# Layer norm scalars of a macaron Mamba block: the per-row chains computed on ACT instead of POOL

## The edit

The norm chains leave POOL. ACT computes them with its own activations: Copy for the mean and the shift, Ln with an epsilon bias and then Exp with scale -0.5 for the inverse root, Identity for the gain; the second norm does its two roots in one Exp and its two shifts in one Copy. ACT now waits itself for DVE's moments and residual sums, at the slots where POOL did or one later, and the semaphores between POOL and ACT for these values go. Per tile, 15 small POOL instructions are replaced by 14 ACT instructions. The functions Ln and Exp belong to the same table set that the kernel keeps loaded outside the Silu places.

```diff
-            def inverse_root(f, steps, t, first, scale, eps, out):
-
-                wait(pool, f.pool, t * steps + first - 1)
-                pool.tensor_scalar(f.ve[:, :], f.var, scale, eps, ALU.mult, ALU.add).then_inc(f.pool, 1)
-                pool.wait_ge(f.pool, t * steps + first)
-                pool.tensor_tensor(out[:, :], f.ve[:, :], minus_half[:, :], ALU.pow).then_inc(f.pool, 1)
-
-            def shift(f, t):
-
-                wait(pool, f.pool, t * FFN_POOL + RSTD)
-                pool.tensor_scalar(f.shift[:, :], f.mean, f.rstd[:, 0:1], f.mean_sign, ALU.mult, ALU.mult)\
-                    .then_inc(f.pool, 1)
+            pool.wait_ge(pool_consts, 5)
...
-                j = tile_starting(m, X_RSTD, PRE_STEP)
-                if j is not None:
-                    t = nb * TILES + j
-                    pool.wait_ge(pre.dve, t * PRE_DVE + MOMENTS)
-                    inverse_root(pre, FFN_POOL, t, VAR_EPS, pre.var_scale, LN_EPS, pre.rstd)
-                    shift(pre, t)
...
-                j = tile_starting(m, X_RES, PRE_STEP)
-                if j is not None:
-                    t = nb * TILES + j
-                    pool.wait_ge(mid.dve, t * MID_DVE + RESIDUAL2)
-                    pool.tensor_scalar(mid.minus_mean[:, :], mid.total[:, :], -1.0 / DM, None, ALU.mult)\
-                        .then_inc(mid.pool, 1)
-                j = tile_starting(m, X_RSTD2, PRE_STEP)
-                if j is not None:
-                    t = nb * TILES + j
-                    base = t * MID_POOL
-                    pool.wait_ge(mid.act, t * MID_ACT + SQUARED2)
-                    inverse_root(mid, MID_POOL, t, VAR_EPS2, 1.0 / DM, LN_EPS, mid.rstd)
-
-                    inverse_root(mid, MID_POOL, t, VAR_RMS, (1.0 + RMS_EPS) / DM, RMS_EPS * LN_EPS, mid.rrms)
-                    pool.wait_ge(mid.pool, base + RSTD_RMS)
-                    pool.tensor_tensor(mid.shift[:, :], mid.minus_mean[:, :], mid.rstd[:, :], ALU.mult)\
-                        .then_inc(mid.pool, 1)
-                    pool.tensor_tensor(mid.shift_rms[:, :], mid.minus_mean[:, :], mid.rrms[:, :], ALU.mult)\
-                        .then_inc(mid.pool, 1)
-                    pool.tensor_scalar(mid.gain[:, :], mid.rstd[:, :], 1.0, None, ALU.add).then_inc(mid.pool, 1)
...
-                j = tile_starting(m, Y_RES, POST_STEP)
-                if j is not None:
-                    t = pb * TILES + j
-                    pool.wait_ge(post.dve, t * POST_DVE + POST_RESIDUAL)
-                    wait(pool, post.squared, t)
-                    wait(pool, post.pool, (t - 1) * FFN_POOL + SHIFTED)
-                    pool.tensor_scalar(post.mean, post.total[:, :], -1.0 / DM, None, ALU.mult).then_inc(post.mean_made, 1)
-                j = tile_starting(m, Y_RSTD, POST_STEP)
-                if j is not None:
-                    t = pb * TILES + j
-                    pool.wait_ge(post.squared, t + 1)
-                    inverse_root(post, FFN_POOL, t, VAR_EPS, post.var_scale, LN_EPS, post.rstd)
-                    shift(post, t)
...
+                act.wait_ge(f.act, (t + 1) * (PRE_SHIFT if f is pre else POST_SHIFT))
                 act.activation(f.l[:, :], x[:, :], ACT.Identity, scale=f.rstd[:, :], bias=f.shift[:, :])\
                     .then_inc(f.normed, 1)
+
+            def pre_norm(t):
+
+                base = t * PRE_SHIFT
+                act.wait_ge(pre.dve, t * PRE_DVE + MOMENTS)
+                act.activation(pre.minus_mean[:, :], pre.mv[:, 0:1], ACT.Copy, scale=-1.0).then_inc(pre.act, 1)
+                act.activation(pre.ln_var[:, :], pre.mv[:, 1:2], ACT.Ln, bias=ln_eps[:, :]).then_inc(pre.act, 1)
+                act.wait_ge(pre.act, base + PRE_LN)
+                act.activation(pre.rstd[:, :], pre.ln_var[:, :], ACT.Exp, scale=-0.5).then_inc(pre.act, 1)
+                act.wait_ge(pre.act, base + PRE_ROOT)
+                act.activation(pre.shift[:, :], pre.minus_mean[:, :], ACT.Copy, scale=pre.rstd[:, :]).then_inc(pre.act, 1)
+
+            def post_squares(t, x):
+
+                base = t * POST_SHIFT
+                act.wait_ge(post.dve, t * POST_DVE + POST_RESIDUAL)
+                act.activation(post.minus_mean[:, :], post.total[:, :], ACT.Copy, scale=-1.0 / DM).then_inc(post.act, 1)
+                act.wait_ge(post.act, base + POST_MEAN)
+                wait(act, post.trans, t)
+                act.activation(post.l[:, :], x[:, :], ACT.Square, bias=post.minus_mean[:, :],
+                               accum_out=post.squares[:, :]).then_inc(post.act, 1)
+
+            def post_norm(t):
+
+                base = t * POST_SHIFT
+                act.wait_ge(post.act, base + POST_SQUARES)
+                act.activation(post.ln_var[:, :], post.squares[:, :], ACT.Ln, scale=1.0 / DM, bias=ln_eps[:, :])\
+                    .then_inc(post.act, 1)
+                act.wait_ge(post.act, base + POST_LN)
+                act.activation(post.rstd[:, :], post.ln_var[:, :], ACT.Exp, scale=-0.5).then_inc(post.act, 1)
+                act.wait_ge(post.act, base + POST_ROOT)
+                act.activation(post.shift[:, :], post.minus_mean[:, :], ACT.Copy, scale=post.rstd[:, :])\
+                    .then_inc(post.act, 1)
+
+            def mid_squares(nb, t):
+
+                base = t * MID_ACT
+                act.wait_ge(mid.dve, t * MID_DVE + RESIDUAL2)
+                act.activation(mid.minus_mean[:, :], mid.total[:, :], ACT.Copy, scale=-1.0 / DM).then_inc(mid.act, 1)
+                act.wait_ge(mid.act, base + MEAN2)
+                wait(act, trans2, t)
+                wait(act, conv_dve, nb * CH * CONV_STEPS)
+                act.activation(mid.xn[:, :], mid.x[:, :], ACT.Square, bias=mid.minus_mean[:, :],
+                               accum_out=mid.squares[:, :]).then_inc(mid.act, 1)
+
+            def mid_norm(t):
+
+                base = t * MID_ACT
+                act.wait_ge(mid.act, base + SQUARES2)
+                act.activation(mid.ln_vars[:, 0:1], mid.squares[:, :], ACT.Ln, scale=1.0 / DM, bias=ln_eps[:, :])\
+                    .then_inc(mid.act, 1)
+                act.activation(mid.ln_vars[:, 1:2], mid.squares[:, :], ACT.Ln, scale=(1.0 + RMS_EPS) / DM,
+                               bias=ln_rms_eps[:, :]).then_inc(mid.act, 1)
+                act.wait_ge(mid.act, base + LN_RMS)
+                act.activation(mid.roots[:, :], mid.ln_vars[:, :], ACT.Exp, scale=-0.5).then_inc(mid.act, 1)
+                act.wait_ge(mid.act, base + ROOTS2)
+                act.activation(mid.shifts[:, :], mid.roots[:, :], ACT.Copy, scale=mid.minus_mean[:, :])\
+                    .then_inc(mid.act, 1)
+                act.activation(mid.gain[:, :], mid.roots[:, 0:1], ACT.Identity, bias=1.0).then_inc(mid.act, 1)
...
+                j = tile_starting(m, X_RSTD, PRE_STEP)
+                if j is not None:
+                    pre_norm(nb * TILES + j)
...
                 j = tile_starting(m, X_SQUARE, PRE_STEP)
                 if j is not None:
+                    mid_squares(nb, nb * TILES + j)
+                j = tile_starting(m, X_NORM2, PRE_STEP)
+                if j is not None:
                     t = nb * TILES + j
-                    act.wait_ge(mid.pool, t * MID_POOL + MINUS_MEAN)
-                    wait(act, trans2, t)
-                    wait(act, conv_dve, nb * CH * CONV_STEPS)
-                    act.activation(mid.xn[:, :], mid.x[:, :], ACT.Square, bias=mid.minus_mean[:, :],
-                                   accum_out=mid.var).then_inc(mid.act, 1)
-                j = tile_starting(m, X_NORM2, PRE_STEP)
-                if j is not None:
-                    t = nb * TILES + j
-                    act.wait_ge(mid.pool, t * MID_POOL + GAIN)
+                    mid_norm(t)
+                    act.wait_ge(mid.act, t * MID_ACT + GAIN2)
                     wait(act, skip_stored, t * 16)
                     wait(act, pre.pool, (t + (j < TILES - 1)) * FFN_POOL + ROUNDED)
                     act.activation(pre.l[:, :], mid.x[:, :], ACT.Identity, scale=mid.gain[:, :],
-                                   bias=mid.shift[:, :]).then_inc(mid.act, 1)
-                    act.activation(mid.xn[:, :], mid.x[:, :], ACT.Identity, scale=mid.rrms[:, :],
-                                   bias=mid.shift_rms[:, :]).then_inc(mid.act, 1)
+                                   bias=mid.shifts[:, 0:1]).then_inc(mid.act, 1)
+                    act.activation(mid.xn[:, :], mid.x[:, :], ACT.Identity, scale=mid.roots[:, 1:2],
+                                   bias=mid.shifts[:, 1:2]).then_inc(mid.act, 1)
...
                     if j is not None:
                         t = (b - 1) * TILES + j
-                        act.wait_ge(post.mean_made, t + 1)
-                        wait(act, post.trans, t)
-                        act.activation(post.l[:, :], post.x[j % 2][:, :], ACT.Square, bias=post.mean,
-                                       accum_out=post.var).then_inc(post.squared, 1)
```

(54 more changed lines are left out.)

## The program it belongs to

```python
def _layernorm(x, axis=-1, eps=1e-05):
    m = jnp.mean(x, axis=axis, keepdims=True)
    v = jnp.var(x, axis=axis, keepdims=True)
    return (x - m) / jnp.sqrt(v + eps)
# ffn:   both operands rounded to an FP6 grid with one scale per 32 values, then x @ w.T + bias
# mamba: rmsnorm, x @ W_in, causal convolution of 4 taps, silu, x @ W_x, softplus for dt,
#        the scan h = a * h + bx over 2048 steps for 16 states of 1024 channels,
#        y = sum(h * c), gate with silu(z), y @ W_out, residual
x = L0_attn_x                                    # (4, 2048, 512) float32
x = x + 0.5 * _L0_ffn_ref(_layernorm(x), weight, bias)
x = x + _L0_attn_ref(_layernorm(x), ...)
x = x + 0.5 * _L0_ffn_ref(_layernorm(x), weight, bias)
```

## The kernel as it stood

| engine | busy us | share of the span | instructions |
|---|---|---|---|
| DVE | 4195.7 | 89% | 3437 |
| POOL | 3859.3 | 82% | 3610 |
| PE | 3854.4 | 82% | 8720 |
| ACT | 2936.9 | 62% | 5845 |

### Its profile

The page is one execution under the profiler, slowest core; times in us unless marked ns, Lnnn a source line. Parts: engine busy times, 40 slices in busy tenths (PEclk is TensorE's granted clock), DMA queues, the critical chain, the costliest instruction groups (busy, mean ns, idle before and its releaser), DMA issues. The chain is left out here.

```text
span 4701.1 us, 37298 instructions
## 1 busy us (share of the span) xinstructions
PE 3854.4 (82%) x8720; PEld 1621.9 (34%) x8720; DVE 4195.7 (89%) x3437; ACT 2936.9 (62%) x5845; POOL 3859.3 (82%) x3610
## 2 busy tenths in 40 slices
PE   5677897979879797887979889797887979789766
PEld 2232333424333333333434333343333334333322
DVE  2599898999989899898999989899898999989993
ACT  2566666666666666666666666666666666666651
POOL 2488888988888888888888888888988889888793
PEclk7898998999989899998989999899998989899888
DMA  2302012120301213012121301212021121201200
GB/s 65 110 25 102 23 39 94 43 102 27 104 29 41 95 36 104 28 59 76 37 99 32 108 21 41 95 39 102 30 80 54 41 95 36 104 23 37 83 14 14
DMA packets 126155, 279.91 MB, mean 60 GB/s; under 512 B 23392, under 2 KB 23392, under 8 KB 125936
## 3 DMA queue, kind: packets, MB, share of 16 engines
q1 hardware_dynamic: 125936, 277.54, 17.6%
HBM read 242.85 MB, written 34.64 MB: 59 GB/s over the span
## 5 line engine op out<-in xcount | busy, mean ns | idle before, releaser
L519 POOL TENSOR_TENSOR bx<-u,b_all 128x1024 f32<-128x1024 f32 x1024 | 2409.7, 2356 | 402.0 <-DVE hs L1125 374.1
L1125 DVE TENSOR_TENSOR_SCAN hs<-hs,bx 128x1024 f32<-128x1024 f32 x1024 | 2344.4, 2289 | 204.1 <-POOL bx L519 179.3
L856 PE MATMUL ys<-prod,ident 128*128 128x512 f32 x3584 | 1756.8, 627 | 332.8 <-DVE prod L1102 251.1
L665 ACT ACTIVATE hs<-dt,neg_a 128x512 f32<-128x512 f32 x2048 | 1331.9, 682 | 33.0
L1102 DVE TENSOR_TENSOR prod<-hs,c_all 128x1024 f32<-128x1024 f32 x1024 | 1244.9, 1216 | 22.7 <-issue 7.8
L856 PEld LDWEIGHTS ys<-prod,ident 128*128 128x128 f32 x3584 | 681.3, 197 | 1293.3 <-issue 757.5
L661 ACT ACTIVATE states<-hs 128x2 f32<-128x2 f32 x1022 | 173.1, 169 | 1194.4 <-DVE prod L1102 1190.4
L816 PE MATMUL xb<-xnT,w_in 128*128 128x512 f32 x1024 | 464.7, 597 | 3.9 <-ACT zs L739 2.1
L816 PE MATMUL pre_bank<-xnT,w_in 128*128 128x512 f32 x1024 | 465.2, 597 | 3.0 <-ACT zs L739 2.9
L816 PE MATMUL post_bank<-w_out,zs 128*128 128x512 f32 x1024 | 460.1, 592 | 4.0 <-issue 1.6
L816 PE MATMUL pre_bank<-ffn_wT,pre_qT 128*128 128x512 f32 x512 | 320.9, 785 | 172.6 <-ACT xnT L718 170.9
(11 more groups left out here) (117 smaller groups left out, 3625.7 us busy)
## 6 DMA issues: line engine op xcount, KB each, us to landing
w_in<-in_L_attn_W_in SPq DMA_DIRECT2D x256, 256.0 KB, 2.6
b_all<-params_d SPq DMA_DIRECT2D x128, 512.0 KB, 7.1
c_all<-params_d SPq DMA_DIRECT2D x128, 512.0 KB, 7.0
pre_x<-in_L_attn_x SPq DMA_DIRECT2D x64, 256.0 KB, 2.9
skip_d<-pre_l SPq DMA_DIRECT2D x64, 256.0 KB, 2.0
post_x<-skip_d SPq DMA_DIRECT2D x64, 256.0 KB, 2.7
out_dram<-post_x SPq DMA_DIRECT2D x64, 256.0 KB, 2.1
dt_raw<-params_d SPq DMA_DIRECT2D x16, 256.0 KB, 3.5
```

Source lines behind the costliest of these rows:

```text
L519: pool.tensor_tensor(bx[:, (m + 1) % 2, :, :], u[:, k % 2, :].rearrange("p (o t) -> p o t", o=1).to_broadcast((P, 2, BT)), b_all[:, 2 * q: ...
L665: act.activation(hs[:, n % RING, h, :], dt[:, k % 2, :], ACT.Exp, scale=neg_a[:, k, 2 * q + h:2 * q + h + 1]).then_inc(decay_ready, 1)
L856: ins = pe.matmul(ys[:, :], ident[:, :], prod[:, pair % PRODS, h, :], start=i + h == 0, stop=i + h == PAIRS)
L1125: dve.tensor_tensor_scan(hs[:, m % RING, :, :].rearrange("p h t -> p (h t)"), hs[:, m % RING, :, :].rearrange("p h t -> p (h t)"), bx[:, m ...
```

## On the chip

New time over old: 0.9600, so faster.

The changed kernel takes 4510.35 us, the median of four runs (4509.36 to 4512.92), against 4698.36 us for the kernel before on the same chip. The ratio is 0.9600 with a 95% interval of 0.9583 to 0.9617: 188 us less. The forecast was 4560 us with a range of 4500 to 4660.

What follows compares the result with a forecast made beforehand. DVE was taken to bound the kernel; of 225.5 us of its waits for POOL, about 175 go and some 35 come back, 140 us less, giving 4560 us, 8 times in 10 between 4500 and 4660.

Steps and rivals of the forecast that it cites:

- the waits for POOL: DVE's largest idle time: 179.3 us before the scan and 46.2 us before the reciprocal of post_s, together 225.5 us.
- How much of the wait would go: Of DVE's 225.5 us of waits for POOL, about 175 us were expected to go.
- one tile: Without POOL's 2.14 us stall and second norm's chain, bx comes 4.5 us earlier, more than DVE's 4.03 us wait.
- other waits: DVE's waits after chains of about 1 us shrink only in part, or turn into waits for PE or ACT.
- What ACT pays: ACT takes on 896 instructions, 170 us, perhaps 200 with gaps; the extra 11 us a block fit.
- The price of 190 ns: Time taken for each one-column activation on ACT, 14 a tile, giving 170 us for 896.
- What comes back: Some 35 us return as DVE's waits for late decays, convolution input or PE's banks.
- The credit that paid for nothing: ACT's own wait for mid_gain, 107.6 us, goes and is set against ACT's new work.
- The way to a slower kernel: In-order ACT makes decays 2 to 4 us late in several slots a tile: 16 us a block, about 4730 us; slower 0.09.

## Afterwards

### Why the prediction was right, and where its sizes were off

**The main cause.** The gain of 188 us comes from the second norm's chain leaving POOL's in-order stream. With that chain's waits and operations put back on POOL on tiles that nobody reads, everything else as changed, the kernel took 4721.47 us instead of 4510.35; with the change made for the second norm alone it took 4511.62. The other two norms' chains, put back on POOL alone in the same way, cost 24 us.

**What bounds the kernel.** The forecast said that DVE sets the pace and that the waits for POOL are its largest idle time: 179.3 us before the scan, 46.2 us before the reciprocal. That held. DVE's busy time stayed (4195.7 and 4190.0 us), and the two waits fell to 13.6 and 2.2 us.

**How much of the wait would go: 175 us forecast, 209.7 measured.** The forecast time was 4560 us, 140 below the kernel before; the measured 4510.35 lies only 10 us inside the lower end of the range. This is the term that was mis-sized, by 34.7 us. The forecast worked one tile out rightly: POOL stalled 2.14 us for ACT's squares, ran 2.36 us of chain, and the bx behind it was late by 4.03 us. It then said that other waits follow chains of about 1 us and will shrink only in part. That step failed. The short chains of the first and third norm were not behind the waits: with both still on POOL and the second norm moved, DVE waited only 34.4 us for bx and 2.2 us for post_s. The other large waits followed the second norm's chain too, as the timeline of the kernel before shows for two more tiles of the same block:

```profile
2133.74 0.19 POOL L439 TENSOR_SCALAR mid_ve<-mid_squares 128x1 f32<-128x1 f32 x1
...
2138.80 2.30 DVE L1125 TENSOR_TENSOR_SCAN hs<-hs,bx 128x1024 f32<-128x1024 f32 x1 [3.61 <-POOL bx L519]
...
2197.22 0.19 POOL L439 TENSOR_SCALAR mid_ve<-mid_squares 128x1 f32<-128x1 f32 x1
...
2199.55 1.27 POOL L458 TENSOR_TENSOR post_x<-post_x,half_bias 128x512 f32<-128x512 f32 x1
...
2201.23 0.25 DVE L977 RECIPROCAL post_rs<-post_s 128x16 f32<-128x16 f32 x1 [2.78 <-POOL post_s L452]
```

In the first POOL did not stall at all: rounding and dequantising the next tile and then a chain of 2.38 us made the bx late by 3.61 us. In the second the last feed-forward's bias came behind the same two, and the scales with it. Stall and work count together: the operations of all norms alone on POOL cost 107.5 us, the waits alone 71.9 us, both 224.7.

**Why this chain and not the others.** Its root operations stand in a slot in which, for three of a block's four tiles, POOL also rounds and dequantises the next tile (2.1 us), and behind ACT's sum of squares, which for one tile of a block is itself behind three Silus and two table loads of 1.28 us. The first norm's chain waits longer in total (104.6 us for its moments, with the second norm moved), but in three of its four slots of a block there is hardly anything beside it but bx. This is read from the slot tables and the timelines. No run moved a chain to another slot, so the share of the place is not separated from that of the chain's length, seven operations in one go against three.

**What ACT pays.** The forecast put 170 us of work on ACT, perhaps 200 with gaps, and said that it fits. ACT's busy time rose by 172.2 us, but that agreement is luck. The price of 190 ns was near for seven of the fourteen new groups, of one or two columns each: 186 to 203 ns as Copy, Identity or Exp with constant scale. It was low for the other seven: 279 to 295 ns as Ln or with a scale taken from a tile. The fourteen sum to 216.0 us; what brings the busy time down again is that neighbours overlap, as the second Ln starts 0.19 us after the first, which takes 0.28 us. The Trainium skill (ScalarE: Activation LUTs, Rules for kernel authors) budgets about 0.3 us for an activation whose bias is a one-column operand, besides the time of its elements; for all 896 that would make 269 us as an estimate. The trace agrees for the four Ln groups, which have such a bias (279 to 284 ns); the other durations are those given above.

**What comes back.** Of 35 us expected back as late decays, convolution input or PE's banks, 23.9 us net came. The decays took 23.8 us (24.3 to 48.1), and 13.7 us more came before DVE's product with no releaser shown; the waits for convolution input stayed (46.7 and 45.7 us), and those for PE's post_bank fell by 10.0. So the decays were named rightly, the other two were not. With 34.7 us more going than forecast, 11.1 less coming back and 5.7 us less busy time of DVE, the span became 191.5 us shorter where 140 were forecast.

**No table was reloaded for it.** The logarithm and the exponential run between the Silu places with the set that is loaded there. The trace shows the same four groups of 48 table loads of 1283 ns, 61.6 us each, before and after. It agrees with the Trainium skill (ScalarE: Activation LUTs, Table sets), which lists exp and ln in one set.

**The credit that paid for nothing.** The forecast set against ACT's new work that its wait of 107.6 us for mid_gain goes. It went, but with ACT fully independent of POOL's chains and POOL loaded as before the kernel took 4735.0 us, 35.6 more than the kernel before. So what the freed wait was worth is less than what ACT's new work cost; the two were not measured apart, and what it is worth once POOL is free stays open. The loss does not stand in DVE's waits for POOL (224.8 us there, 225.5 before), although ACT's sum of squares reached POOL later (POOL's idle time before the roots was 67.8 us, against 47.3). It stands in DVE's wait for decays, 45.7 us against 24.3, and in some 7 us each before the residual sums and the product.

**The way to a slower kernel** did not come about. The forecast gave as its strongest case a time of 4730 us, with 16 us a block lost to late decays. But the slots with a Silu or with the second norm's chain did not make the decays 2 to 4 us late each: in a block in the middle of the changed kernel (2000 to 2290 us) DVE's longest wait for them was 1.73 us. The wait for decays grew by 23.8 us over the whole run, not by 16 us a block.

**The first and third norm's part is neutral.** Moving the first and the third norm as well takes 20.8 us off DVE's wait for bx and adds 18.2 us to its wait for decays; the time is 4510.35 with and 4511.62 us without it. The two changes nearly cancel.

### What to carry to other kernels

On an engine that works in order, price a small chain by the slot it stands in: the stall ahead of it plus its own time plus whatever else is in that slot, less the slack before the next operation that the bounding engine needs. Here eight small operations and two waits a tile cost 211 us in the second norm's slots, and seven in the slots of the others cost 24 us, though POOL idled longer ahead of them (194.2 us against 165.1). Before moving all chains of a kind, find the one that stands behind a producer that can be late and ahead of a consumer that can't wait, and try that one alone first: here it gave the whole gain, 4511.62 us against 4510.35.

### What was not expected of the hardware

- Removing a wait can bring less than the work that removes it costs: with ACT making its own values, and so free of a wait of 107.6 us, and with POOL's load kept, the kernel became 0.76% slower than before (interval 0.61 to 0.91). DVE's wait for ACT's decays grew from 24.3 to 45.7 us while its waits for POOL stayed at 225 us.
- A one-column activation is not one price: 186 to 203 ns for Copy, Identity and Exp with constant or no scale, 279 to 295 ns for Ln and for Copy with a scale read from a tile, over 64 instances each. POOL's power operation on one column took 551 to 566 ns and its multiply and add 190 ns, so the chain of the second norm is 2.36 us on POOL and about 1.1 us on ACT (2081.47 to 2082.60 in one tile, five operations).
- When the load comes can matter more than its sum: with the second norm's operations and waits put back on POOL it was busy 3718.5 us, with those of the first and third norm 3718.0 us, and the kernels took 4721.47 and 4534.04 us.
